# Attention without DMA transposes: two heads a step on the row halves of TensorE

### What does this kernel compute?

```
q_hk = (hidden_q @ Wq.T).reshape(b, s, H, K)
q_big = jnp.einsum('bshk,hkq->bshq', q_hk, w_kc_q)
kv_rope = kv_c * cos[None] + _rotate_half(kv_c) * sin[None]
q_r = jnp.einsum('bshq,hqr->bhsr', q_big, W_qr)
k_r = jnp.einsum('bld,hdr->bhlr', kv_rope, W_kr)
scores = jnp.einsum('bhsr,bhlr->bhsl', q_r, k_r)
attn = jax.nn.softmax(scores, axis=-1)
ctx_c = jnp.einsum('bhsl,bld->bhsd', attn, kv_rope)
ctx_lat = jnp.einsum('bhsd,hkd->bshk', ctx_c, w_kc_kv)
out = ctx_lat.reshape(b, s, H * K) @ Wo.T
x = x + out
```

### What was edited?

One step is now a pair of heads, 32 pairs, with a counter n for each tile of 128 queries of a pair. Queries and keys stay where the projection leaves them, head 0 of the pair in partitions 0 to 63 and head 1 in 64 to 127, so that a head's scores are three matmuls of 64 rows, the two heads' in turn; the eight layout DMAs of a pair are gone. The probabilities stay in fp32: GpSimd multiplies them by the inverse sums in place, TensorE transposes them in blocks of 64 queries by 128 keys, the two 64-row halves in turn, into two PSUM tiles `psT`, and ScalarE and VectorE take the high and the low half from there into `pT`. The DMA transposes are gone, those of the next batch's rows too (TensorE turns them through `psQK`). The projection adds up four heads in PSUM instead of sixteen, over two PSUM tiles instead of four, and VectorE takes it 64 times instead of 16.

The core of the diff (semaphores, the inner loops of queries, keys and context on ScalarE and VectorE, and the removed bodies that stand above are left out):

```diff
+    HP = H // 2
+    CX = 7
...
-        pn = [sc.sb(f"pn{i}", [P, 2, S], FP16) for i in range(2 * NT)]
-        pT = [sc.sb(f"pT{i}", [P, 2, NT, S], FP16) for i in range(3)]
-        cx = sc.sb("cx", [P, 2, 2, S], FP16)
-        nmx = sc.sb("nmx", [P, NT])
-        rsum, rinv = sc.sb("rsum", [P, NT]), sc.sb("rinv", [P, NT])
+        Q = [sc.sb(f"Q{i}", [P, 2, S], FP16) for i in range(2)]
+        K = [sc.sb(f"K{i}", [P, 2, S], FP16) for i in range(2)]
+        p32 = [[sc.sb(f"p32_{i}_{h}", [P, S]) for h in range(2)] for i in range(2)]
+        pT = [sc.sb(f"pT{i}", [P, 2, 2, NT, S], FP16) for i in range(2)]
+        cx = [sc.sb(f"cx{c}", [P, 2, S], FP16) for c in range(CX)]
+        nmx, rsum, rinv = (sc.sb(n, [P, 2, 2]) for n in ("nmx", "rsum", "rinv"))
...
-        psO = [sc.ps(f"psO{i}") for i in range(NT)]
...
+        psO = [sc.ps(f"psO{i}") for i in range(2)]
+        psT = [sc.ps(f"psT{part}") for part in range(2)]
+        psS = [sc.ps(f"psS{h}") for h in range(2)]
...
-        @block.sync
-        def _(sp):
...
-            for G in range(NH):
-                for t in range(NT):
-                    slot = G % 2 * NT + t
...
-                    sp.wait_ge(s_pn, NT * G + t + 1)
-                    if t == 0:
-                        upto(sp, s_ctx, G - 2)
-                    sp.dma_start_transpose(pT[G % 3][:, :, :, t * P:(t + 1) * P].rearrange("p h l s -> p (h l) s"),
-                                           pn[slot][:, :, :].rearrange("p h l -> p (h l)")).then_inc(s_T[G % 2], 16)
...
+        def half_of(n, part, hl):
+            first = n % NT * P + part * R
+            return pT[n // NT % 2][:, hl, :, :, first:first + R]
+        def turned_half(part):
+            return psT[part][:, :].rearrange("p (h l s) -> p h l s", h=2, l=NT)
...
+        def unit(p, t):
+            i = 2 * (p - 3) + t // 3
+            if not 0 <= i < NT * NH // 4 or t == 0:
+                return None
+            return (i, *((0, 3), (3, 4), (0, 4))[t - 1])
...
+            for p in range(NP):
+                for t in range(NT):
+                    n = NT * p + t
+                    pool.wait_ge(s_r, n + 1)
+                    for h in range(2):
+                        nc.gpsimd.tensor_scalar(p32[n % 2][h][:, :], p32[n % 2][h][:, :], rinv[:, n % 2, h:h + 1],
+                                                1.0, ALU.mult, ALU.mult).then_inc(s_norm, 1)
...
+            def queries(p, first, end):
+                b, h = p // HP, p % HP
...
+                for i in range(first, end):
...
+            def scores(p, t):
+                for i, j in ((0, 0), (0, 1), (1, 0)):
+                    for h in range(2):
+                        rows = slice(h * R, (h + 1) * R)
+                        last = nc.tensor.matmul(psS[h][:, :], Q[p % 2][rows, i, t * P:(t + 1) * P],
+                                                K[p % 2][rows, j, :], start=(i, j) == (0, 0), stop=(i, j) == (1, 0))
+                        if (i, j) == (1, 0):
+                            last.then_inc(s_S, 1)
+            def turned(n):
+                for h in range(2):
+                    pe.wait_ge(s_norm, 2 * n + h + 1)
+                upto(pe, s_tlo, 2 * n)
+                for h in range(2):
+                    for l in range(NT):
+                        for part in range(2):
+                            rows = slice(part * R, (part + 1) * R)
+                            last = nc.tensor.transpose(
+                                psT[part][:, (h * NT + l) * R:(h * NT + l + 1) * R],
+                                p32[n % 2][h][rows, l * P:(l + 1) * P], keep.ident[rows, part * R:(part + 1) * R])
+                            if (h, l) == (1, NT - 1):
+                                last.then_inc(s_tp, 1)
+            def context(p, h):
+                b = p // HP
+                pe.wait_ge(s_tlo, 2 * NT * (p + 1))
+                upto(pe, s_clo, 2 * p + h)
+                split_matmuls(nc, psC[:, :], [(lambda hl, l=l: keep.kvs[:, B + b, hl, l * P:(l + 1) * P],
+                                               lambda hl, l=l: pT[p % 2][:, hl, h, l, :])
+                                              for l in range(NT)]).then_inc(s_ctx, 1)
+            def project(i, first, end):
+                g, t = i // NT, i % NT
+                if first == 0:
+                    pe.wait_ge(s_clo, 4 * g + 4)
+                    upto(pe, s_acc, i - 1)
+                for k in range(first, end):
+                    head = 4 * g + k
+                    cs = lambda hl: cx[head % CX][:, hl, t * P:(t + 1) * P]
+                    ws = lambda hl: keep.wvo[:, head % H, hl, :]
+                    nc.tensor.matmul(psO[t % 2][:, :], cs(0), ws(0), start=k == 0, stop=False)
+                    nc.tensor.matmul(psO[t % 2][:, :], cs(0), ws(1), start=False, stop=False)
+                    last = nc.tensor.matmul(psO[t % 2][:, :], cs(1), ws(0), start=False, stop=k == 3)
+                if end == 4:
+                    last.then_inc(s_out, 1)
...
+            for p in STEPS:
+                for t in range(NT):
+                    n = NT * p + t
+                    if real(n):
+                        if t == 0:
+                            pe.wait_ge(s_klo, p + 1)
+                            pe.wait_ge(s_qlo, p + 1)
+                        upto(pe, s_exp, 2 * n)
+                        scores(p, t)
+                    if t == 0 and 0 <= p - 2 < NP:
+                        context(p - 2, 1)
+                    if t == 1 and p + 1 < NP:
+                        queries(p + 1, 4, 12)
+                    if t == 2 and 0 <= p - 1 < NP:
+                        context(p - 1, 0)
+                    if t == 3 and p + 2 < NP:
+                        pe.wait_ge(s_qlo, p + 2)
+                        if at := coming(p, t - 1, MOVED):
+                            pe.wait_ge(s_xlo, NT * at[0] + at[1] + 1)
+                        keys(p + 2)
...
+                    if real(n - 1):
+                        turned(n - 1)
+                    if t == 0 and p + 1 < NP:
...
+                        pe.wait_ge(s_klo, p + 2)
+                        queries(p + 1, 0, 4)
...
+            def high(n, part):
+                a.wait_ge(s_tp, 2 * n + part + 1)
+                if n % NT == 0:
+                    upto(a, s_ctx, 2 * (n // NT - 2) + 2)
+                nc.scalar.activation(half_of(n, part, 0), turned_half(part), ACT.Copy).then_inc(s_thi, 1)
+            def exponentials(n, h):
+                i = n % 2
+                a.wait_ge(s_max, 2 * n + h + 1)
+                upto(a, s_r, n - 1)
+                upto(a, s_tp, 2 * (n - 2) + 2)
+                nc.scalar.activation(p32[i][h][:, :], psS[h][:, :], ACT.Exp, bias=nmx[:, i, h:h + 1],
+                                     accum_out=rsum[:, i, h:h + 1]).then_inc(s_exp, 1)
...
+            for p in STEPS:
+                for t in range(NT):
+                    n = NT * p + t
+                    if real(n - 2):
+                        high(n - 2, 0)
+                        high(n - 2, 1)
+                    if real(n):
+                        exponentials(n, 0)
+                        exponentials(n, 1)
...
+            def inverses(n):
+                i = n % 2
+                v.wait_ge(s_exp, 2 * n + 2)
+                upto(v, s_norm, 2 * (n - 2) + 2)
+                nc.vector.tensor_scalar(rinv[:, i, :], rsum[:, i, :], 1.0 / PSC, None, ALU.mult)
...
-                nc.vector.tensor_reduce(nmx[:, st:st + 1], psS[st % 2][:, :], AX.X, ALU.max,
+                nc.vector.reciprocal(rinv[:, i, :], rinv[:, i, :]).then_inc(s_r, 1)
+            def maxima(n, h):
+                v.wait_ge(s_S, 2 * n + h + 1)
+                nc.vector.tensor_reduce(nmx[:, n % 2, h:h + 1], psS[h][:, :], AX.X, ALU.max,
                                         negate=True).then_inc(s_max, 1)
...
+            def low(n, part):
+                v.wait_ge(s_thi, 2 * n + part + 1)
+                nc.vector.tensor_tensor(half_of(n, part, 1), turned_half(part), half_of(n, part, 0),
+                                        ALU.subtract).then_inc(s_tlo, 1)
+            def take(i):
+                v.wait_ge(s_out, i + 1)
+                xs = keep.x[:, NT * (i // H) + i % NT, :]
+                nc.vector.scalar_tensor_tensor(xs, psO[i % 2][:, :], 1.0 / SC, xs, ALU.mult, ALU.add).then_inc(s_acc, 1)
...
+            for p in STEPS:
+                for t in range(NT):
+                    n = NT * p + t
+                    if real(n - 2):
+                        low(n - 2, 0)
+                    if real(n):
+                        maxima(n, 0)
+                        maxima(n, 1)
+                    if real(n - 2):
+                        low(n - 2, 1)
+                    if real(n):
+                        inverses(n)
+                    if t == 0 and (u := unit(p - 1, 3)):
+                        take(u[0])
+                    if t == 3 and (u := unit(p, 2)):
+                        take(u[0])
...
```

(232 more changed lines are left out.)

94 lines of the change are left out of this document (20 added, 74 removed).

### What did one profiled run look like?

How to read it: one execution, slowest core, us unless ns; L and a number is a source line. 1 busy time by engine, 2 the same in 40 slices (tenths; PEclk the granted TensorE clock), 3 DMA queues, 4 the chain that set the end, 5 groups by cost and what they waited for, 6 DMA issues and landing times. The chain is left out here.

```text
span 2003.1 us, 24749 instructions
## 1 busy us (share of the span) xinstructions
PE 1677.2 (84%) x7972; PEld 827.1 (41%) x7973; DVE 1147.1 (57%) x2343; ACT 755.4 (38%) x1443; POOL 173.4 (9%) x204
## 2 busy tenths in 40 slices
PE   5365429997679997278979988999979999999999
PEld 3233314443346664123433433444434444444444
DVE  6889873433542221387777787878866333333332
ACT  3223341101443332167757767777743101111100
POOL 2234335000000001010010010000000000000000
PEclk8665659999889999589989999999989999999999
DMA  7355245001652223678988997988850000100001
GB/s 244 114 165 196 90 150 230 1 1 43 229 173 83 83 83 104 216 160 166 176 152 159 177 183 151 165 160 162 159 163 22 22 22 22 43 1 0 1 27 58
DMA packets 371714, 227.97 MB, mean 114 GB/s; under 512 B 301984, under 2 KB 320672, under 8 KB 370080
## 3 DMA queue, kind: packets, MB, share of 16 engines
q1 hardware_dynamic: 361184, 197.35, 40.7%
q0 software_dynamic: 6720, 22.03, 3.4%
q10 hardware_dynamic: 3712, 7.34, 1.1%
HBM read 89.01 MB, written 42.21 MB: 66 GB/s over the span
## 5 line engine op out<-in xcount | busy, mean ns | idle before, releaser
L1197 ACT ACTIVATE f_silu<-f_psG 128x512 f32<-128x512 f32 x88 | 52.5, 597 | 552.9 <-PE f_psU L155 552.9
L1246 DVE SCALAR_TENSOR_TENSOR f_silu<-f_psU,f_silu 128x512 f32<-128x512 f32 x88 | 60.9, 692 | 310.5 <-ACT f_silu L1197 310.5
L1625 ACT ACTIVATE pn<-p,rinv 128x512 f16<-128x512 f32 x256 | 183.0, 715 | 88.9 <-DVE rinv L1690 88.9
L1700 DVE TENSOR_REDUCE nmx<-psS 128x1 f32<-128x512 f32 x256 | 174.8, 683 | 65.3 <-PE psS L1582 64.9
L1631 ACT ACTIVATE p<-psS,nmx 128x512 f32<-128x512 f32 x256 | 174.7, 682 | 77.2 <-DVE nmx L1700 77.0
L1695 DVE SCALAR_TENSOR_TENSOR pn<-p,rinv,pn 128x512 f16<-128x512 f32 x256 | 190.7, 745 | 15.4 <-ACT pn L1625 15.4
L1550 PE MATMUL psC<-pT,kvs 128*128 128x512 f16 x256 | 98.9, 386 | 50.7 <-DVE cx L1735 50.7
L155 PE MATMUL f_psD<-f_w,f_hT 128*128 128x512 f16 x352 | 133.5, 379 | 0.0
L154 PE MATMUL f_psD<-f_w,f_hT 128*128 128x512 f16 x352 | 133.5, 379 | 0.0
L153 PE MATMUL f_psD<-f_w,f_hT 128*128 128x512 f16 x352 | 133.5, 379 | 0.0
L1231 DVE SCALAR_TENSOR_TENSOR x<-f_psD,x 128x512 f32<-128x512 f32 x96 | 65.2, 689 | 97.3 <-PE f_psD L155 97.3
(11 more groups left out here) (288 smaller groups left out, 3388.2 us busy)
## 6 DMA issues: line engine op xcount, KB each, us to landing
e_raw<-in_w_e SPq DMA_DIRECT2D x24, 768.0 KB, 4.7
KK<-k_pair SPq DMA_DIRECT2D x128, 128.0 KB, 2.5
f_raw<-in_w SPq DMA_DIRECT2D x12, 1024.0 KB, 5.1
expert_inputs<-zeros SPq DMA_DIRECT2D x8, 1280.0 KB, 7.9
e_x<-expert_inputs SPq DMA_DIRECT2D x39, 256.0 KB, 2.7
expert_outputs<-e_y SPq DMA_DIRECT2D x39, 256.0 KB, 2.0
Q<-q_pair SPq DMA_DIRECT2D x128, 64.0 KB, 2.0
f_raw<-in_w_s SPq DMA_DIRECT2D x6, 768.0 KB, 6.2
```

The lines of the kernel that those rows point to most:

```text
L1625: nc.scalar.activation(pn[slot][:, 0, :], p32[t][:, :], ACT.Copy, scale=rinv[:, t:t + 1]).then_inc(s_phi, 1)
L1700: nc.vector.tensor_reduce(nmx[:, st:st + 1], psS[st % 2][:, :], AX.X, ALU.max, negate=True).then_inc(s_max, 1)
```

### How long did it take before?

| | us |
|---|---|
| median of 3 runs | 2006.3 |
| lowest, highest | 2004.19, 2006.54 |
| the profiled execution, its own time | 2005.19 |
| the profiled execution, its span | 2003.1 |
| TensorE busy | 1677.2 (84%) |
| VectorE busy | 1147.1 (57%) |
| ScalarE busy | 755.4 (38%) |
| GpSimd busy | 173.4 (9%) |

### What did the forecast say?

TensorE was taken to bound the kernel: 19.9 us of work plus 1.6 us of waits make 21.5 us a pair, 2.45 more than before; times 32 that is 78 us, giving 2085 us. Range 2025 to 2160 us.

### Did it help?

The edit cost 1.0% of the run time.

| | us |
|---|---|
| before, median of 4 runs beside it | 2006.21 |
| after, median of 4 runs | 2026.49 (2022.63 to 2028.15) |
| ratio after to before | 1.0101, 95% interval 1.0083 to 1.0118 |
| the profiled execution after: its own time, its span | 2024.86, 2023.2 |

The account below looks back on a forecast made before the run.

Parts of the forecast that it names:

- TensorE bounds both kernels: Score stage: TensorE's matmuls fill 17.1 of 19.05 us a pair before; after, it needs 19.9 us at best, 26 at worst.
- The half-height work: Scores and transposes on TensorE, halves side by side: 24 score matmuls 2.6 us, 64 transposes 3.6 us a pair.
- 1.6 us of waits a pair would stay: New attention stage: 1.6 us of waits added to TensorE's 19.9 us, giving 21.5 us a pair.
- the prediction's own sum: Old score stage, per pair: 79 matmuls 0.217 us apart make 17.1 of 19.05 us; the rest is waits.
- The rest are waits for what comes back through the transposes: Old score stage: what 17.1 us of matmuls leave of 19.05 us a pair is waiting for results returned through the transposes.
- The DMA work removed was mostly off the path: Attention stage: the DMA work that the change removes mostly did not set the old kernel's time; no size given.
- The loop through `psT`: New attention: a tile's transposes wait for the previous tile's halves and maxima, 4.2 to 5.1 us a tile, 17 to 20.5 a pair.

### Why the prediction had the direction right and the size four times too large

The main cause of the measured +20 us: the change gives TensorE about 2.2 us more work for each pair of heads (17.3 us of busy time became 19.5) and takes away 1.6 us of its idle time (1.8 us became 0.2), and in the new kernel TensorE sets the pace. Its busy time from 900 to 1440 us went from 489.8 to 534.6 us, that is to 99%, while a pair went from 19.12 to 19.69 us. From the first to the last scores this makes 15.4 us; the scores begin 6.1 us sooner, and the tail behind them is 9.9 us longer. The measured 2026.5 us lies just inside the lower end of the stated range, but three quarters of the forecast change are missing.

- **TensorE bounds both kernels: right for the new one; the old one was held by TensorE's work and by waits for VectorE and DMA, told below.** With 14 of 16 transposes left out of the new kernel it took 1987.9 instead of 2026.5 us; with the transposes in an order that overlaps less, 2051.9.
- **The half-height work (matmuls and transposes on 64 of the 128 rows) costs 6.2 us a pair beyond the 63 full matmuls (2.6 of scores, 3.6 of transposes, if the halves run side by side): nearly right in sum, wrong in its parts.** They do run side by side. Measured by the starts it is about 5.8 us. The transposes take 0.55 us a tile instead of 0.9: I had charged each pair of them the 0.113 us of a full 128-column transpose, but with 64 columns it is about half. The scores take 0.74 us instead of 0.65, and each change between full and half height costs some 0.09 us (0.31 instead of 0.216 from start to start; a change from fp16 to fp32 at full height costs none, 0.21), which the prediction did not have. The Trainium skill says under "TensorEngine Tiling (Array Packing)", Key Properties, that changing the tiling mode drains TensorE; the trace agrees in that each change costs these 0.09 us.
- **1.6 us of waits a pair would stay: this step failed.** I took over most of the idle time of the old kernel (1.95 us by the prediction's own sum), as if any kernel with such a chain had it, and gave no row for it. Measured: 0.2 us. 1.4 us over 32 pairs is 45 us of the 59 us by which the forecast was too high; the transposes and scores make up most of the other 14. With 0.2 in place of 1.6 the same sum gives 20.1 us a pair and about 2040 us.
- **"The rest are waits for what comes back through the transposes": wrong, and the reason for the failed step.** Leaving most of the DMA transposes out of the old kernel brought only 10 us (1995.7), and TensorE still waited 44.9 us of 540, 37.0 of them for one VectorE copy. There was a single PSUM tile for the context, the next context could not start before VectorE had copied the last one out, and VectorE came to that copy late, behind a maximum and a low half. Moving this one copy a tile earlier, with the DMA transposes in place, brought the old kernel to 1987.2 us; the copy moved and the transposes left out, 1966.3. So two things held TensorE in turn: the copy, ahead of the contexts, and close behind it the DMAs that lay out the queries, ahead of the scores, which the transposes delay. Each hides what the other costs.
- **The DMA work removed was mostly off the path: right as far as it went,** 10 us alone, but about 21 us once the copy is out of the way.
- **The loop through `psT`, the one buffer for the transposed probabilities (17 to 20.5 us a pair), might bind: it did not.** TensorE waited 2.1 us of 540 for it.

The change thus removed both holds of the old kernel at once. The transposes and the layout DMAs are gone from the queue; and a context's twelve matmuls now stand together, with VectorE's copy in the same tile, so that the copy ends 5.1 to 6.0 us before the next context starts, where in the old kernel 29 of the 56 contexts from 900 to 1440 us started 0.15 us after it. That this order is what freed the copy is read from the program and the traces; in the new kernel it was not tried by making the copy late again, but in the old one moving the copy ended these waits. What was gained, 1.6 us a pair, was spent on TensorE's own transposes and changes of height, 2.2 us. The old kernel with that one copy moved takes 1987.2 us, 39 us less than the new one.

### What carries over to other kernels?

Idle time of the bounding engine belongs to a particular wait, not to the kernel: before carrying it over to a new schedule, find which of the things that it waits for ends it, and ask whether the new schedule still has that one. Where two things hold an engine in turn, taking away either shows little (10 and 18 us here, both together 39); take both away before calling one harmless. And work moved from a DMA queue to the engine that sets the pace lengthens that engine's path, so it pays only if the waits that it removes are larger than it.

### What did the runs show of the hardware that was not expected?

- Half-height matmuls on different row halves start in pairs even when the program has three of one half ahead of three of the other (2026.5 us either way, the starts of a pair 0.003 us apart). With eight transposes of one half ahead of eight of the other, the overlap is partial and the tile takes 1.60 instead of 1.29 us. The Trainium skill says under "TensorE: Matmul & The Clock Gate", Part 3, that matmuls start in strict program order; in this trace the second head's first score starts with the first head's first, so here the measurement decides.
- A pair of fp32 transposes of 64 queries by 128 keys on the two halves costs about 0.06 us from start to start (seven pairs fewer shortened a tile by 0.44 us), against 0.113 us for one full transpose (sixteen in 1.97 us, the first one's 0.27 us apart).
- GpSimd's multiplication by a scalar took 0.73 us for 128x512 fp32 numbers, beside VectorE at 81% busy, and of its 170 us of work in 540 nothing shows among the matmuls' waits:

```profile
L1494 POOL TENSOR_SCALAR p<-p,rinv 128x512 f32<-128x512 f32 x256 | 184.3, 732 | 436.3 <-DVE rinv L1707 436.3
```
